# Second attention: statistics of keys and values moved to PSUM, keys turned in the query bank, their sum on POOL directly behind the products

## The diff under test

- `kv_st`: rows 1, 4 and 5 of the statistics of keys and values now lie in PSUM bank 3; rows 0, 2 and 3 stay in SBUF. In `levels` the difference of maximum and minimum goes to row 4 and not to row 2.
- `key_bank`: keys 1 to 3 are turned into bank 7 and no longer into bank 3. So PE waits for the rotation of the query in that bank before it turns a key, and for ACT's copy of the key before the next query product.
- `q_bank`: the first four queries take banks 6, 7, 2, 4 and 5, with waits to match; the second half's normalised input is turned in bank 7 and no longer in bank 6.
- POOL: `key_sum` directly behind `key_products`.
- DVE: `max13(0)` in unit 10 and no longer in 9, `min13(0)` and `levels_c` in 11 and no longer in 10.

```diff
         def key_bank(o):
 
-            return 3 if o else 0
+            return 7 if o else 0
 
         def q_bank(f, k):
 
-            return 6 + k if f == 0 else 2 + k if f < 4 else 7
+            return ((6, 7), (6, 2), (2, 4), (5, 4))[f][k] if f < 4 else 7
...
-                if n in (3, 7, 11):
-                    key_sum(*{3: (1, 0), 7: (0, 1), 11: (1, 1)}[n])
                 if n // 2 + 2 < 2 * PAIRS_B:
                     rope_sum(n // 2 + 2, n % 2)
                 if n == 0:
                     split("xn1_ready", 1, "x_split")
                 if n in (2, 6, 10):
-                    key_products(*{2: (1, 0), 6: (0, 1), 10: (1, 1)}[n])
+                    keys = {2: (1, 0), 6: (0, 1), 10: (1, 1)}[n]
+                    key_products(*keys)
+                    key_sum(*keys)
...
             square_sums("rms1", 1)
             copy_kv(1, 0)
             act.wait_ge(ev("rms1_turned"), 2)
-            transposed_copy(1, 6, g1_c, "xn1_ready")
+            transposed_copy(1, 7, g1_c, "xn1_ready")
...
             def levels(st, done, count, step):
 
-                step(dve.tensor_tensor(st(2), st(0), st(1), ALU.subtract))
-                step(dve.tensor_scalar(st(2), st(2), 1e-5, 1.0 / QMAX, ALU.max, ALU.mult))
+                step(dve.tensor_tensor(st(4), st(0), st(1), ALU.subtract))
+                step(dve.tensor_scalar(st(2), st(4), 1e-5, 1.0 / QMAX, ALU.max, ALU.mult))
...
                 def st(row):
-                    a = kv_stat[:, row, kv, half, :]
+                    o = order(kv, half)
+                    a = kv_stat[:, row, kv, half, :] if row in (0, 2, 3) else ps[:, 3, (row * 4 + o) * 8:(row * 4 + o) * 8 + 8]
...
-                if n == 9:
+                if n == 10:
                     max13(0)
-                if n == 10:
+                if n == 11:
                     min13(0)
                     levels_c(0, slice(0, 2 * FG))
...
                 bank = q_bank(f, k)
                 n = 2 * f + k
                 if p < 2:
-                    n = n - 1 if f > 1 else 0
+                    n = {2: 1, 4: 4, 7: 6}.get(n, 0)
                 if n > 0:
                     pe.wait_ge(ev("q_rotated"), n)
                 half = p // PAIRS_B
                 cols, w = slice(half * HALF, (half + 1) * HALF), (wqT, wqrT)[k]
+                if k == 0 and f in (8, 12):
+                    pe.wait_ge(ev("kT_ready"), f // 4)
...
-            pe.wait_ge(ev("q_rotated"), 1)
-            turn_x("rms1", 6, 1)
+            pe.wait_ge(ev("q_rotated"), 2)
+            turn_x("rms1", 7, 1)
             pe.wait_ge(ev("xn1_ready"), 3)
             pe.wait_ge(ev("kv_copied"), 1)
             kv_products(0, 1)
             pe.wait_ge(ev("xn1_ready"), 4)
-            pe.wait_ge(ev("q_rotated"), 2)
+            pe.wait_ge(ev("q_rotated"), 3)
             kv_products(1, 1)
+            pe.wait_ge(ev("kv_copied"), 2)
...
                 if n in (3, 7, 11):
-                    if n > 3:
-                        pe.wait_ge(ev("kT_ready"), 2 if n == 7 else 3)
+                    pe.wait_ge(ev("q_rotated"), 2 * (n + 5))
                     turn_keys(*{3: (1, 0), 7: (0, 1), 11: (1, 1)}[n])
```

## What the kernel has to compute

```python
def qgroup(w):                       # groups of 128
    scales = jnp.clip(wmax - wmin, 1e-05, None) / QMAX
    base = jnp.clip(jnp.round(-wmin / scales), 0.0, QMAX)
    wq = (jnp.clip(jnp.round(w2 / scales) + base, 0.0, QMAX) - base) * scales

xn = rms(hidden_states, g1)
q = (xn @ qgroup(w_q).T) ...         # 8 heads of 128
k = (xn @ qgroup(w_k).T) ...         # 2 heads of 128
v = (xn @ qgroup(w_v).T) ...
k = qgroup(k)
q = q * cos + rot_half(q) * sin
k = k * cos + rot_half(k) * sin
v = qgroup(v)
scores = q @ k.T / sqrt(128)         # causal, softmax over keys
o = attn @ v
h = hidden_states + o @ qgroup(w_o).T
...
logits = hn @ w_gate.T               # top 2 of 8 experts, whose weights go through qgroup too
```

## Baseline

| | us |
|---|---|
| median of 3 runs | 431.87 |
| lowest and highest | 429.06, 432.12 |
| the profiled execution | 434.64 |
| its span in the profile | 432.9 |
| PE busy | 362.9 (84%) |
| DVE busy | 315.3 (73%) |
| ACT busy | 238.7 (55%) |
| POOL busy | 165.9 (38%) |

### Its profile

The page is one execution under the profiler, slowest core; times in us unless marked ns, Lnnn a source line. Parts: engine busy times, 40 slices in busy tenths (PEclk is TensorE's granted clock), DMA queues, the critical chain, the costliest instruction groups (busy, mean ns, idle before and its releaser), DMA issues.

```text
span 432.9 us, 7591 instructions
## 1 busy us (share of the span) xinstructions
PE 362.9 (84%) x2626; PEld 288.0 (67%) x2626; DVE 315.3 (73%) x824; ACT 238.7 (55%) x744; POOL 165.9 (38%) x139
## 2 busy tenths in 40 slices
PE   1979898899998975675957958988988999999996
PEld 0656565566677863354745747967777778888885
DVE  4688999976652489764882973568969989986564
ACT  2269797889973555514753624465545625536431
POOL 5044455555551337465544558451350040120000
PEclk9989999999999997876997979999989999999999
DMA  6511010101100200000000001204102100000001
GB/s 206 165 27 37 14 39 27 37 14 38 39 2 0 86 1 1 2 0 0 2 0 0 2 1 42 86 2 127 44 0 86 43 2 0 2 2 3 0 12 38
DMA packets 19577, 13.28 MB, mean 31 GB/s; under 512 B 2250, under 2 KB 18644, under 8 KB 19540
## 3 DMA queue, kind: packets, MB, share of 16 engines
q1 hardware_dynamic: 14308, 9.52, 7.4%
q10 hardware_dynamic: 5232, 3.29, 2.7%
HBM read 12.27 MB, written 0.52 MB: 30 GB/s over the span
## 4 chain that ended last, share of the span: by engine, by line
PE 44%; DVE 18%; POOL 15%; issue 14%; ACT 7%; DMA 1%; DVEq 0%; SPq 0%; ACTq 0%; POOLq 0%
POOL px L409 4%; PE ps L1695 4%; DVE px L869 4%; PE ps L1687 4%; POOL qrT L404 3%; PE ps L1370 3%; PE ps L1352 3%; PE ps L1552 3%; PE ps L1662 3%; PE ps L1666 3%; PE ps L1667 2%; PE ps L1334 2%; PE ps L1663 2%; PE ps L1512 2%; POOL px L378 2%
## 5 line engine op out<-in xcount | busy, mean ns | idle before, releaser
L378 POOL TENSOR_TENSOR px<-px,rec 128x1024 f32<-128x1024 f32 (+1 forms) x32 | 47.0, 1468 | 64.2 <-DVE rec L882 64.2
L762 ACT ACTIVATE oT<-ps,weight_stat 128x512 f32<-128x512 f32 x56 | 38.3, 685 | 50.6 <-PE ps L1663 50.4
L520 ACT ACTIVATE px<-px,negm 128x129 f32<-128x129 f32 (+1 forms) x128 | 56.6, 447 | 10.0 <-DVE negm L877 10.0
L1239 DVE SCALAR_TENSOR_TENSOR oT<-ps,weight_stat,oT 128x512 f32<-128x512 f32 x56 | 41.7, 748 | 22.2 <-ACT oT L762 18.1
L409 POOL TENSOR_TENSOR px<-px,rec 128x1024 f32<-128x1024 f32 (+1 forms) x16 | 30.4, 1902 | 47.5 <-DVE rec L1068 47.5
L869 DVE CUSTOM_DVE_ANT_0 px<-ps,bias 128x128 f32<-128x128 f32 (+1 forms) x128 | 37.9, 351 | 4.7 <-PE ps L1334 4.0
L1370 PE MATMUL ps<-pt,v_sb 128*64 128x128 f32 x384 | 28.9, 286 | 8.5 <-DVE pt L890 5.6
L1370 PEld LDWEIGHTS ps<-pt,v_sb 128*64 128x64 f32 x384 | 21.3, 140 | 20.3 <-DVE pt L890 11.5
L1512 PE MATMUL ps<-kT,qrT 128*128 128x128 f32 (+1 forms) x128 | 33.7, 388 | 0.3 <-ACT kT L659 0.3
L890 DVE COPY pt<-ps 128x512 f32<-128x512 f32 x32 | 21.7, 680 | 15.8 <-PE ps L1352 15.8
L1352 PE MATMUL ps<-identf,px 128*128 128x128 f32 x192 | 27.5, 279 | 5.1 <-POOL px L378 5.1
(11 more groups left out here) (238 smaller groups left out, 963.4 us busy)
## 6 DMA issues: line engine op xcount, KB each, us to landing
wraw<-in_L_ffn_w SPq DMA_DIRECT2D x12, 192.0 KB, 2.6
bias<-in_fside_16xSxS ACTq DMA_DIRECT2D x8, 256.0 KB, 2.7
bias<-in_fside_16xSxS ACTq DMA_DIRECT2D x8, 128.0 KB, 2.2
k_rot<-in_L_ffn_w SPq DMA_DIRECT2D x2, 448.0 KB, 3.2
kv_sb<-in_L_ffn_w SPq DMA_DIRECT2D x2, 448.0 KB, 3.4
kv_sb<-in_L_ffn_w SPq DMA_DIRECT2D x4, 192.0 KB, 3.1
x_sb<-in_x SPq DMA_DIRECT2D x2, 256.0 KB, 4.7
wq_full<-in_L_cond_Wq SPq DMA_DIRECT2D x1, 512.0 KB, 8.0
```

The source lines that it names most:

```text
L378: pool.tensor_tensor(px[u][:, :, 0:W], px[u][:, :, 0:W], rec[u][:].unsqueeze(2).to_broadcast([P, 4, W]), ALU.mult).then_inc(s_norm, 1)
L520: ins = act.activation(px[u][:, k, 0:W + 1], px[u][:, k, 0:W + 1], ACT.Exp, bias=negm[u][:, k:k + 1], scale=-1.0, accum_out=sums[u][:, k:k ...
L762: act.activation(gate[n % NBUF], ps[:, 2 * (n % 2), :], ACT.Silu, scale=st[n // (2 * FG) % 2][:, 2, s:s + 1]).then_inc(ev("gate_ready"), 1)
L1239: dve.scalar_tensor_tensor(out=up[n % NBUF], in0=ps[:, 2 * (n % 2) + 1, :], scalar=st[n // (2 * FG) % 2][:, 2, FG + s:FG + s + 1], in1=gat ...
```

## Forecast, written ahead of the run

Rounds alternate between PE-bound and bound by a chain through all engines, with DVE late from its lock with POOL. Terms 3.3 + 2.7 + 4.2 + 4.0 = 14.2 off the 431.87 median gave 417.7 us, range 411.5 to 425.5.

## On the chip

The kernel now needs 3.4% less time.

The changed kernel takes 415.66 us (median, 415.52 to 417.89) where the kernel before took 431.06 beside it (429.06 to 432.12): a ratio of 0.966, with a 95% interval of 0.961 to 0.971. The forecast was 417.7, the range 411.5 to 425.5. The profiled execution took 415.52 us (span 413.8), that of before 434.64 (span 432.9). The profiles differ by 19.1 us and the medians by 15.4, since the profiled execution of before was 3.6 above its median.

The account below looks back on a forecast made before the run.

Parts of the forecast that it names:

- The lock between DVE and POOL: DVE and POOL exclude each other on two SBUF inputs or SBUF-to-SBUF tensor_scalar; freed, levels takes 1.45 us, not 4.24.
- B: Units 2 to 4: earlier levels, no key-sum wait, keys in bank 7 +0.8, mix slow: -2.7 us (ends -5.6, -1.6).
- The price of PSUM: DVE statistics steps: +0.03 us per instruction touching PSUM, 0.2 a round.
- A: Units 0 to 2: L1037 unstretched, clock staying up behind a gap of 1.0: -3.3 us; -1.0 if it falls.
- C: Units 6 to 8: B again, with more clock to win: -4.2 us, ends -7.0 and -3.0.
- The key sum: POOL's sum directly behind key products lets PE turn keys without waiting: 1.6 us in B.
- D: Units 9 to 12: expert-weight statistics one unit later, PE's gap 1.2, L1118 at 263.4: -4.0 us, clock low -2.3.
- The first: Rival: the clock stays up in B and C too, 412.0 us; 24%.
- The second: Rival: the clock falls at all four places, 424.0 us; 18%.
- The third: Rival: PSUM spares nothing, a write costing what the lock cost; only key sum and D remain, 426.3 us; 8%.
- The fourth: Rival: keys in bank 7 put PE in series in units 4 and 8, slower, 436.5 us; 6%.
- The fifth: Rival: the gain is lost again behind the attention to an earlier-starting stall, about 430 us; 6%.

Follow-up runs that it names:

- e6: Changed kernel with statistics row 1 back in SBUF, rows 4 and 5 still in PSUM: 418.98 us, ratio 0.969 to the kernel before.
- e2: Changed kernel with all statistics rows back in SBUF, banks and moves kept: 425.77 us, ratio 0.985 to the kernel before.
- e3: Kernel before with only the key sum and expert-weight statistics moved; statistics in SBUF, old banks: 425.12 us, ratio 0.982.
- e10: Changed kernel with 13 idle matmuls in PE's wait ahead of the first keys: 416.8 us, ratio 0.965 to the kernel before.
- e4: Changed kernel with only POOL's key sum back behind normalise_b: 422.62 us, ratio 0.975 to the kernel before.
- e1: Changed kernel with the key sum and expert-weight statistics moved back; PSUM rows and new banks kept: 426.87 us, ratio 0.987.
- e8: Changed kernel with DVE's scaling of expert weights (L1119) moved from unit 12 to 13, rounding from 13 to 14: 412.17 us, ratio 0.954.
- e7: Changed kernel with six idle matmuls filling PE's gap in units 3 and 7: 412.49 us, ratio 0.952 to the kernel before.

## Looking back

### Why the prediction was right, and where not

**The lock between DVE and POOL** was read rightly. L906, L907 and L1037 went to their free times, as costed, and e6 shows that for a tensor_tensor it is the two SBUF inputs. The query product of B moved by 8.3 us (197.62 to 189.31), of which 5.5 came from ahead of unit 2: 2.8 here, against 2.6 forecast.

**The price of PSUM** I took as 0.03 us per instruction, too much: L913 takes 174 ns there and took 171 in SBUF, L1009 writes it in 1203 against 1195. The Trainium skill (VectorE: DVE Perf Modes, The TRN2 errata) has a fixed part of 120 cycles from PSUM and 58 from SBUF; by that, an estimate, 0.065 us more for each, L913 would stand at 236 ns. These forms don't bear it out.

**A** came out at -3.8 against -3.3, with one half of the reasoning right. The lock's share is 1.0, as computed: e2 and e3, which keep it, have 10.4 against 9.4. The other 2.8 are a fall of the clock that both profiles of before show. That it went because the gap shrank from 2.0 to 1.0 is the step that failed: e2 and e3 have a gap of 1.99 and full clock, and in e10 the gaps are 1.04 and 0.84, as in the changed kernel, and the clock falls behind the second. So 2.3 of the 3.3 forecast rest on a reason that the runs refute; the clock stayed up all the same, in all eight profiles with a gap of 1.0 and no fill ahead of it, and why isn't shown.

**B and C** came out at -4.6 and -6.2 against -2.7 and -4.2, inside their own ends. The gap of about 2.0 (1.91 and 1.90) and the slow mix (3.37 and 3.29) came as said. The rows of the kernel before that the terms are set against are the earlier trace rows and this one, the first scores of unit 4:

```profile
205.29 0.67 PE L1512 MATMUL ps<-kT,qrT 128*128 128x256 f32 x2
```

In B the 2.0 us of difference are made up of these terms. I left the keys and part of the scores at the low clock, +0.7; the clock was back by then (keys 0.60, scores 0.59). From the product to the keys it takes 3.96 us (189.31 to 193.27) where before took 6.23 (197.62 to 203.85), 2.3 less against the 1.6 that I gave the key sum: product and mix were partly at full clock. The keys in bank 7 I costed at +0.8; from the keys to the first scores it takes 1.93 us (193.27 to 195.20) against 1.44 (203.85 to 205.29), +0.5, and e2 against e3 measures 0.2. The last 0.3 are `levels`, 2.8 against 2.6, and rounding. C differs by 2.0 as well; its terms were not taken apart.

The key sum itself I priced at its wait, 1.6. Where the clock stays up behind that wait this is nearly right, 1.8 (B of e4); where it falls, the round loses 3.0 to 3.4 (C of e4, B and C of e1). That is why my expectation of e1 (421) was too low. In e4 (419.5 expected) the profiled execution, 419.29, came close, and the median, 422.62, did not.

**D** is the step that missed in the other direction: -1.6 against -4.0. Its first half held. The gap before the product fell from 4.71 to 1.23 at full clock; two steps of `levels_c` were held, for 1.44 and 1.19; L1119 started 3.3 us sooner, measured from unit 8 (19.7 less the 16.4 by which that unit had moved), against 3.5. But I followed L1118 only to its start. I didn't ask who is queued behind it on DVE: a copy for PE's mix. The 2.09 us of waiting for POOL, and L1119's 2.85 instead of 1.99, went to that copy, to a PE gap of 2.43 and a slow mix. With that gap but no fall behind it the move gives 3.3 us (e6: 39.0 - 35.7); e8, which puts L1119 behind the copy and has neither, gives 5.6.

**The sum** of the places gave 14.2, and the profiles differ by 19.1: A +0.5, B +1.9, C +2.0, D -2.4, ahead of unit 0 +1.8, behind unit 14 +1.1. Against the medians, which differ by 15.4, the forecast gain is 1.2 too small; the forecast time is 2.0 too high, as the other 0.8 is the median of before, 431.87 when I forecast and 431.06 beside the changed kernel. That the forecast is this close is partly luck: before's profile lay 3.6 above its median, and D's error cancels that of B or of C.

**The rivals.** The first (clock up in B and C, 412.0) didn't come by itself, and e7 made it: 412.49. Its B and C lie 6.0 and 7.6 below before, against 5.6 and 7.0 in the rival; that the sum fits so well is luck, since its D gives 1.8 where the rival has 4.0. The second (down everywhere) didn't happen in A. The third (PSUM spares nothing) is excluded by the 171 and 166 ns; what the time would have been in its case e2 shows, 425.8 against the 426.3 worked out. The places don't fit as well as the total: nothing in B and 2.1 in C for the key sum, 1.6 in D, and 2.8 in A, where the rival had nothing. The fourth had a true place and a false price: e2 has its condition, statistics that free nothing and keys in bank 7, and is faster than before, not slower, as the detour costs 0.65 in all. The fifth didn't come: unit 14 starts 18.0 sooner and the end comes 19.1 sooner.

**Open:** what decides whether the granted clock falls. Each fall seen in the second attention followed one of PE's gaps, but equal gaps had different ends: 1.91 in unit 7 of e4 (up) and 1.90 of after (down), 1.99 in e3 (up) and 2.00 in the first profile of before (down), 0.84 in after (up) and in e10 (down), 2.44 in e6 (up) and 2.43 in after (down). So the 2.8 us of A are measured but not explained, and the same holds for why after has its first fall in B. How often each fall comes in executions that were not profiled isn't known either.

### What to carry to other kernels

Where a small DVE step takes as long as a POOL instruction beside it, look at which of its inputs are in SBUF: with an input of each held step moved to PSUM, seven such steps went from 4.24 us to 1.44, at 3 ns more for a step that had not been held. A wait of PE can cost more than its length when work at the lowered clock follows; price it with the rows of both levels. Fill it with idle products only after trying, since a fill saved 1.3 us a round in one place and merely moved the fall from another. When a block of work is moved on an engine, follow what is queued behind each of its instructions, not only when they start.

### What the runs showed of the hardware

- A tensor_tensor of 128x8 with two SBUF inputs is held by a running POOL tensor_tensor even where it writes PSUM: 1.24 us against 0.17 (L906 in e6 and in after, both started 0.06 us behind POOL's L404). With one input from PSUM it isn't held. A tensor_scalar of 128x8 from SBUF to SBUF is held as well (L907, 1.19 us in place B of before), and isn't when its input comes from PSUM (0.17 in after). A reciprocal of 128x8 from SBUF to SBUF took 0.20 us in the middle of a POOL tensor_tensor (L908 at 194.56 in before; POOL's L437, which began at 194.45, held the next step, L910, until 195.20).
- POOL and DVE hold each other both ways: POOL's normalise (L409) of unit 2 takes 2.78 us in e2 and 1.90 in after.
- A tensor_scalar of 128x8 from PSUM to PSUM takes DVE 174 ns, against 171 in SBUF (L913).
- The granted clock fell behind gaps of 0.84, 1.90, 2.43 and 3.24 us, and stayed up behind gaps of 0.84, 1.91, 1.99 and 2.44. In the two profiles with thirteen idle products ahead of the first keys it fell 10 us later, in place A, where the changed kernel without them kept it.
